# Cross attention's opening: first masks as one row spread by TensorE, constant products ahead of the first key product, loads in another order

### What does this kernel compute?

```python
q = split_heads(x @ wq.T + bq)          # x is the layer-normed input
k = split_heads(y @ wk.T + bk)
v = split_heads(y @ wv.T + bv)
scores = jnp.einsum('bhqd,bhkd->bhqk', q, k) / np.sqrt(D_K)
scores = scores + (1.0 - mask[:, None, None, :]) * -10000.0
attn = jax.nn.softmax(scores, axis=-1)
z = jnp.einsum('bhqk,bhkd->bhqd', attn, v)
return z.transpose(0, 2, 1, 3).reshape(b, -1, d) @ wo.T + bo
```

### Which lines change?

The masks of the first four batch rows come as one row of 1 x 1028 values on one partition. TensorE spreads each over the partitions by a product with a row of ones, into a bank that is free at the time, and ScalarE scales it into the addend (it was GpSimd in place). The other masks keep their way. TensorE begins with seven products of a tile of ones with itself, whose results nothing reads. One weight load moves from ScalarE's queue to SyncE's, and SyncE's loads have another order.

```diff
+    WARM = 7
+    def spread_bank(s):
+        return (turned, z)[s % 2]
     def masks_before(s):
-        return min(s, 2) + 1 if s < BG else 4 + min(s - BG, 1) if s < 2 * BG else 4 + s // BG
+        return 1 + min(s - BG, 1) if s < 2 * BG else 1 + s // BG
...
             for s in range(2):
-                pool.wait_ge(shared["mask_loaded"][s], 16)
-                scale_mask(s, 1)
                 pool.wait_ge(shared["keys_t_loaded"][s], 16)
                 subtract_last(s, 1)
...
-            pool.wait_ge(shared["mask_loaded"][2], 16)
-            scale_mask(2, 2)
...
+        def spread_mask(s):
+            if s >= 2:
+                pe.wait_ge(mask_scaled, s - 1)
+            else:
+                pe.wait_ge(shared["mask_loaded"][0], 16)
+            nc.tensor.matmul(spread_bank(s)[:, 0:KEYS], shared["ones"][0:1, 0:P],
+                             shared["mask_row"][0:1, s * KEYS:(s + 1) * KEYS], start=True, stop=True).then_inc(mask_spread, 1)
         if step.first:
+            pe.wait_ge(shared["minus_half_set"], 1)
+            for i in range(WARM):
+                nc.tensor.matmul(z[:, 0:P], shared["ones"][:, 0:P], shared["ones"][:, 0:P], start=True, stop=True)
             key(0)
...
             nc.tensor.transpose(front[:, 0:P], xn[:, 0, :], const["identity"]).then_inc(xn_turned, 1)
+            spread_mask(0)
             pe.wait_ge(xn_copied, 1)
             nc.tensor.matmul(front[:, P:2 * P], weight("xa_q"), xn_t[:, 0:P], start=True, stop=True).then_inc(q_product, 1)
+            spread_mask(1)
...
         if half == 0 and 0 <= p < B:
+            if p == 0:
+                pe.wait_ge(mask_scaled, BG - 1)
             turn(p, 0)
...
         if half == 1 and p < 0:
             key(p + 3)
+            spread_mask(p + 4)
         if half == 1 and p == TURN_REST:
             pe.wait_ge(xn_done, GROUPS)
+            pe.wait_ge(mask_scaled, BG)
...
+        def scale_mask(s):
+            act.wait_ge(mask_spread, s + 1)
+            nc.scalar.activation(mask_add[:, s * KEYS:(s + 1) * KEYS], spread_bank(s)[:, 0:KEYS], ACT.Identity,
+                                 bias=shared["masked_out"][:, 0:1], scale=-10000.0).then_inc(mask_scaled, 1)
+        if step.first:
+            scale_mask(0)
+            scale_mask(1)
+        if p == -2 and half == 1:
+            scale_mask(2)
...
             last.then_inc(exped, 1)
+        if p == -1 and half == 1:
+            scale_mask(3)
...
-                dve.wait_ge(mask_ready, masks_before(s))
+                if s < BG:
+                    dve.wait_ge(mask_scaled, s + 1)
+                else:
+                    dve.wait_ge(mask_ready, masks_before(s))
...
-            load_mask(0)
-            load_mask(1)
+            sp.dma_start(shared["mask_row"][:, :], mask[:, 0:BG * KEYS]).then_inc(mask_loaded[0], 16)
             sp.dma_start(x[:, D:].rearrange("p (n d) -> p n d", d=D), x_rows[:, 1:, :]).then_inc(x_rest_loaded, 16)
-            load_mask(2)
-            sp.dma_start(const_sb[:, 0:early_at], constants[:, 0:early_at]).then_inc(constants_loaded, 16)
             load_keys(BG)
-            load_mask(3)
+            load_mask(1)
+            sp.dma_start(const_sb[:, 0:early_at], constants[:, 0:early_at]).then_inc(constants_loaded, 16)
+            sp.dma_start(matrix_sb[:, output_at:first_width], matrices[:, output_at:first_width]).then_inc(rows_loaded, 16)
             load_keys(BG + 1)
...
+            nc.gpsimd.memset(ones[:, :], 1.0).then_inc(minus_half_set, 1)
+            nc.gpsimd.memset(masked_out[:, :], 10000.0).then_inc(minus_half_set, 1)
             nc.gpsimd.memset(minus_half[:, :], -0.5).then_inc(minus_half_set, 1)
-            pool.wait_ge(minus_half_set, 1)
+            pool.wait_ge(minus_half_set, 3)
...
-            act.dma_start(matrix_sb[:, output_at:first_width],
-                          matrices[:, output_at:first_width]).then_inc(rows_loaded, 16)
-
-            act.wait_ge(minus_half_set, 1)
+            act.wait_ge(minus_half_set, 3)
             nc.scalar.activation(table_probe[:, :], minus_half[:, 0:1], ACT.Exp)
```

More of the change, by code:

```diff
@@ L286, in cross_attention @@
      scored, maxed, exped, p_turned, p_copied, pv_done, inverted, own_inverted, z_collapsed, inv_spread, z_normed,
-     z_summed, o_product, x_biased, x_updated) = mem.sems(
+     z_summed, o_product, x_biased, x_updated, mask_spread, mask_scaled) = mem.sems(
          "xn_done xn_turned xn_copied q_product q_copied q_spread rest_spread bias_product bias_ready "
@@ L290, in cross_attention @@
          "scored maxed exped p_turned p_copied pv_done inverted own_inverted z_collapsed inv_spread z_normed "
-         "z_summed o_product x_biased x_updated")
+         "z_summed o_product x_biased x_updated mask_spread mask_scaled")
     def position(step):
@@ L352, in gpsimd @@
             if g.n >= 2:
-                pool.wait_ge(shared["mask_loaded"][g.n + 2], 16)
+                pool.wait_ge(shared["mask_loaded"][g.n], 16)
                 scale_mask(g.n * BG, BG)
@@ L362, in gpsimd @@
                 if n == 2:
-                    pool.wait_ge(shared["mask_loaded"][3], 16)
+                    pool.wait_ge(shared["mask_loaded"][1], 16)
                     scale_mask(BG, 1)
@@ L1919, in program @@
         table_probe = mem.sbuf("table_probe", [P, 1])
+        ones = mem.sbuf("ones", [P, P])
+        masked_out = mem.sbuf("masked_out", [P, 1])
         keys_t = mem.sbuf("keys_t", [P, B * KEYS])
@@ L1923, in program @@
         KEY_PIECES = [(s, 1) for s in range(BG)] + [(n * BG, BG) for n in range(1, GROUPS)]
-        MASK_PIECES = [(0, 1), (1, 1), (2, 2)] + [(n * BG, BG) for n in range(1, GROUPS)]
+        MASK_PIECES = [(n * BG, BG) for n in range(GROUPS)]
         keys_t_loaded = [mem.sem(f"keys_t_loaded{i}") for i in range(len(KEY_PIECES))]
@@ L1954, in program @@
                  for i, k in enumerate(("xa", "sa", "cm", "bi", "wa", "gelu", "moe"))]
+        shared.update(ones=ones, masked_out=masked_out, minus_half_set=minus_half_set)
         shared["bi_negated"] = mem.sbuf("bi_negated", [P, 2])
@@ L1985, in program @@
             shared["mask"] = xa_mem.sbuf("mask", [P, B * KEYS])
+            shared["mask_row"] = xa_mem.sbuf("mask_row", [1, BG * KEYS])
             xa, end = cross_attention(nc, xa_mem, shared, bank, t_xa, norms[0], norms[1])
@@ L2045, in _ @@
             sp.dma_start(const_sb[:, early_at:], constants[:, early_at:]).then_inc(params, 16)
-            load_mask(0)
+            sp.dma_start(shared["mask_row"][:, :], mask[:, 0:BG * KEYS]).then_inc(mask_loaded[0], 16)
+            sp.dma_start(x[:, D:].rearrange("p (n d) -> p n d", d=D), x_rows[:, 1:, :]).then_inc(x_rest_loaded, 16)
+            load_keys(BG)
             load_mask(1)
-            sp.dma_start(x[:, D:].rearrange("p (n d) -> p n d", d=D), x_rows[:, 1:, :]).then_inc(x_rest_loaded, 16)
-            load_mask(2)
             sp.dma_start(const_sb[:, 0:early_at], constants[:, 0:early_at]).then_inc(constants_loaded, 16)
-            load_keys(BG)
-            load_mask(3)
+            sp.dma_start(matrix_sb[:, output_at:first_width], matrices[:, output_at:first_width]).then_inc(rows_loaded, 16)
             load_keys(BG + 1)
@@ L2055, in _ @@
             load_keys(BG + 2)
-            load_mask(4)
-            load_mask(5)
+            load_mask(2)
+            load_mask(3)
             sp.dma_start(matrix_sb[:, first_width:], matrices[:, first_width:]).then_inc(rest_loaded, 16)
```

### What does the profiler show before the change?

One profiled execution on the slowest core, in us unless ns is written; L12 is line 12 of the kernel. 1 busy time (PEld: TensorE's weight loads), 2 busy tenths in 40 slices (PEclk: granted clock), 3 DMA queues, 4 the chain that ended last, 5 costly groups with the idle time before them and its releaser, 6 DMA issues.

```text
span 177.3 us, 4849 instructions; the slowest of 8 cores (174.8 to 177.3 us)
## 1 busy us (share of the span) xinstructions
PE 145.7 (82%) x1608; PEld 111.7 (63%) x1608; DVE 139.2 (79%) x544; ACT 110.8 (62%) x345; POOL 67.0 (38%) x104
## 2 busy tenths in 40 slices
PE   0569899999999988577669879899777698889993
PEld 0337677776777756455538556568656487769992
DVE  1375876997898885688796999999999957579894
ACT  0343788889889988266763455556577684585540
POOL 0327290456570210633452222148993445410000
PEclk9999999999999999999996999999999969999999
DMA  4799999998100000000000000000000000000011
GB/s 101 205 299 211 228 321 343 237 221 260 43 0 6 0 0 4 2 4 2 0 4 0 6 0 0 2 4 4 0 0 4 0 4 2 2 0 4 0 30 31
DMA packets 5368, 11.43 MB, mean 64 GB/s; under 512 B 608, under 2 KB 3552, under 8 KB 5216
## 3 DMA queue, kind: packets, MB, share of 16 engines
q1 hardware_dynamic: 4336, 10.34, 21.2%
q10 hardware_dynamic: 1008, 0.79, 1.9%
HBM read 10.86 MB, written 0.26 MB: 63 GB/s over the span
## 4 chain that ended last, share of the span: by engine, by line
PE 51%; DVE 27%; issue 8%; ACT 6%; POOL 3%; DMA 2%; DVEq 0%; ACTq 0%; POOLq 0%
PE all_banks L405 9%; PE all_banks L517 6%; PE all_banks L419 5%; PE all_banks L502 5%; PE all_banks L1836 5%; DVE attention_k_blocks L789 4%; PE all_banks L1850 4%; PE all_banks L484 3%; PE all_banks L1580 2%; DVE attention_shifted L1057 2%; DMA all_keys_t<-in_ctx_t_dram 2%; PE all_banks L1569 2%; ACT attention_v_blocks L977 2%; ACT gelu_hidden L1598 1%; DVE attention_maxima L1052 1%
## 5 line engine op out<-in xcount | busy, mean ns | idle before, releaser
L547 ACT ACTIVATE xa_probs<-xa_masked,xa_neg_max 128x257 f32<-128x257 f32 x64 | 31.8, 502 | 3.3 <-DVE xa_neg_max L564 3.3
L564 DVE CUSTOM_DVE_ANT_0 xa_masked<-all_banks,xa_mask 128x257 f32<-128x257 f32 x64 | 24.4, 420 | 7.9 <-PE all_banks L517 7.7
L536 ACT ACTIVATE xa_probs_t<-all_banks 128x512 f32<-128x512 f32 x32 | 18.9, 591 | 9.9 <-PE all_banks L405 9.3
L405 PE MATMUL all_banks<-all_constants,xa_probs 128*128 128x128 f32 x128 | 21.1, 289 | 1.1 <-ACT xa_probs_t L536 1.0
L405 PEld LDWEIGHTS all_banks<-all_constants,xa_probs 128*128 128x128 f32 x128 | 14.7, 147 | 5.2 <-issue 4.4
L419 PE MATMUL all_banks<-all_keys_t,all_matrices 128*128 128x257 f32 x32 | 12.0, 462 | 5.6 <-DMA all_keys_t<-in_ctx_t_dram 5.6
L789 POOL TENSOR_TENSOR attention_k_blocks<-attention_k_t,all_constants 128x256 f32<-128x256 f32 x16 | 11.1, 715 | 11.1 <-ACT attention_k_t L961 11.1
L517 PE MATMUL all_banks<-xa_k_t,xa_q_blocks 32*128 32x257 f32 x128 | 12.5, 462 | 2.3 <-DVE xa_neg_max L564 1.4
L381 POOL TENSOR_TENSOR xa_own_inv<-xa_inv_den,all_constants 128x512 f32<-128x512 f32 x4 | 4.2, 1049 | 25.6 <-DVE xa_inv_den L702 25.6
L1836 PE MATMUL all_banks<-late_x_t,all_matrices 128*128 128x256 f32 x40 | 11.9, 388 | 0.5 <-ACT moe_gate L1865 0.5
L547 ACT ACTIVATION_READ_ACCUMULATOR xa_probs<-xa_masked,xa_neg_max 128x1 f32 x64 | 12.3, 193 | 0.0
(11 more groups left out here) (242 smaller groups left out, 390.5 us busy)
## 6 DMA issues: line engine op xcount, KB each, us to landing
all_matrices<-in_matrices_dram SPq DMA_DIRECT2D x1, 2756.5 KB, 20.4
all_keys<-in_ctx_rows_dram SPq DMA_DIRECT2D x4, 512.0 KB, 18.0
all_keys_t<-in_ctx_t_dram SPq DMA_DIRECT2D x3, 514.0 KB, 11.8
xa_mask<-in_mask_dram SPq DMA_DIRECT2D x3, 514.0 KB, 17.3
all_keys_t<-in_ctx_t_dram ACTq DMA_DIRECT2D x4, 128.5 KB, 7.4
all_rows<-in_rows_dram SPq DMA_DIRECT2D x1, 384.5 KB, 14.3
xa_mask<-in_mask_dram SPq DMA_DIRECT2D x2, 128.5 KB, 6.9
xa_mask<-in_mask_dram SPq DMA_DIRECT2D x1, 257.0 KB, 9.5
```

What stands on the lines that cost most here:

```text
L405: mm = nc.tensor.transpose(turned[:, at:at + P], probs[s % 2][:, 2 * part + i, c * P:(c + 1) * P], const["identity"])
L536: nc.scalar.activation(probs_t[s % 2][:, 2 * part:2 * part + 2, :, :].rearrange("p i c k -> p (i c k)"), turned, ACT.Copy).then_inc(p_copi ...
L547: last = nc.scalar.activation(probs[s % 2][:, i, :], masked[s % 2][:, i, :], ACT.Exp, bias=neg_max[:, s, i:i + 1], scale=-1.0, accum_out=d ...
L564: nc.vector.tensor_tensor_reduce(masked[s % 2][:, i, :], scores[i][:, 0:KEYS], mask_add[:, s * KEYS:(s + 1) * KEYS], 1.0, BIG, ALU.add, AL ...
```

### How fast was the old version?

| | |
|---|---|
| time, median of 3 runs | 179.72 us (179.26 to 180.23) |
| the profiled execution | 179.05 us |
| its span, slowest core (core 7) | 177.3 us |
| spans of the 8 cores | 174.8 to 177.3 us |
| TensorE busy | 145.7 us (82%) |
| VectorE busy | 139.2 us (79%) |
| ScalarE busy | 110.8 us (62%) |
| GpSimd busy | 67.0 us (38%) |
| chain that ended last, by engine | PE 51%, DVE 27%, issue 8%, ACT 6% |

### What was predicted before the run?

The prediction took TensorE's half-rate chain in the slowest core's opening as the bound: 3.7 us won, 1.2 back for mask products, 1 for VectorE, 0.5 gained from loads, so 2.0 us, 179.7 to 177.7 us, range 175.9 to 179.6.

### What happened to the run time?

New time over old: 1.0087, so slower.

| | before | after |
|---|---|---|
| time, median of 16 runs each | 179.74 us (177.34 to 181.0) | 180.82 us (179.57 to 182.12) |
| ratio to before | | 1.0087, 95% interval 1.0051 to 1.0122 |
| the profiled execution | 179.05 us | 181.01 us |
| its span, slowest core | core 7, 177.3 us | core 4, 179.1 us |
| first key product starts, mean of 8 cores | 4.67 us | 4.88 us |

The three rows on starts are read from each core's timeline: the start of its first key product and of the three transposes of the remaining queries, a point behind the opening where all cores run at the high rate or reach it within 2 us.

A forecast was written before the change was run, and what follows sets the result against it.

The forecast's parts named there:

- The chain in the opening is TensorE's, and it runs at half rate.: Opening of cross attention, slowest core: 12.40 to 17.60 us nearly all TensorE; eight score products take 1.24 us, later 0.72.
- The constant products make the rate rise some microseconds earlier, and the 7.5 us of low-rate chain halve: 3.7 us.: Seven constant products before the first key product raise TensorE's rate earlier; low-rate pieces from 8.79 to 17.60 us save 3.7 us.
- Four mask products of 0.60 us, half of them hidden: 1.2 us back.: On TensorE in the opening: four added mask products at full rate, 2.4 us, about half in existing gaps, cost 1.2 us.
- The first keys land 0.5 us earlier without the mask loads.: First transfers: without broadcast mask loads the first keys, 4.30 us in the chain, come earlier, counted as 0.5 us gained.
- VectorE takes back 1 us of a faster opening.: Ahead of the query transposes: waiting for normalised rows, 1.82 us on core 2 before, takes 1 us off the gain.
- the forecast's terms for TensorE and VectorE: Opening: 3.7 us won by the higher rate, less 1.2 us for mask products, less 1 us taken by VectorE.
- What is won or lost in the opening reaches the end.: After the opening: TensorE follows without a break from 20 to 60 us, so the 2.0 us won should reach the end.
- The other side: Opening: low rate, four mask products at 1.20 us half hidden, score waits; 2.4 us less 0.5 gives 181.6 us; slower 0.11.

### Why was the prediction wrong?

The prediction was 177.7 us (175.9 to 179.6), faster than the 179.7 us of before; the kernel took 180.8 us. TensorE has two rates here: at the low one its products take about twice their later time (1.24 us for eight score products, 0.72 at the high one). The main cause: the four mask products are one partition high, and in these runs work of that height neither raised TensorE's rate nor held it. So 18 of the 32 on the eight cores, all four on three cores, took 1.22 us each, and the products around them stayed at the low rate for longer. Made 128 partitions high and otherwise left alone, they gave a time ratio to the kernel before of 0.9969 (0.9922 to 1.0015) instead of 1.0087 (1.0051 to 1.0122); loaded by broadcast as before, with all else of the change kept, 1.0013 (0.997 to 1.0056). With no constant products in either kernel, height alone took the stretch from the first key product to the query transposes from 15.98 to 13.18 us (means of eight cores).

- *"The chain in the opening is TensorE's, and it runs at half rate."* Right. On the slowest core of before 12.40 to 17.60 us of the chain were nearly all TensorE, at 1.24 us for eight score products that later took 0.72.
- *"The constant products make the rate rise some microseconds earlier, and the 7.5 us of low-rate chain halve: 3.7 us."* This step failed. In the changed kernel five of eight cores rose by 5.7 us and were low again by about 12 us; three, among them the slowest, rose only at 20 to 21 us, where seven of the eight cores of before had risen by about 18.6 us. The constant products were worth 0.75 us in the mean between first key product and query transposes (15.98 us without them, 15.23 with them), and 0.8 us where no mask products stood between (14.04 before, 13.22 with constant products and broadcast masks, which also had the new order of loads). A rate so won does not last by itself: with broadcast masks the three cores that rose early were low again by 10 us too.
- *"Four mask products of 0.60 us, half of them hidden: 1.2 us back."* The size failed, by the rate and by what follows from it. With them put back to broadcast loads the same stretch was 2.0 us shorter. On the slowest cores: at the low rate the first added 0.6 us (from the first query transpose's start to the query product 0.88 us before, 1.50 after), the second and third fell almost wholly into waits that were there before, and the fourth added 1.3 us (start of the second score products to the first probability transposes: 2.18 us before, 3.48 after). Hiding two of four was right. What the forecast had no term for is that these products keep the rate from rising: on the slowest core TensorE was busy for 11.8 of the 12 us from 8 to 20 us, against 9.6 before, and rose 2 us later (at about 20 us).
- *"The first keys land 0.5 us earlier without the mask loads."* They did not: the first key product started at 4.88 us in the mean, 4.67 before. With the loads in the old order it was also 4.88 us, so the order does not matter; a core's start lay anywhere from 4.1 to 6.1 us over all the kernels.
- *"VectorE takes back 1 us of a faster opening."* The mechanism was right, and shows where the rate did rise: with full-height mask products six of eight cores waited again ahead of the query transposes for the normalised rows (0.85 to 1.22 us). A second limit had no term: seven cores waited there for what the fourth key product needs, five of them for the keys' transfer (0.7 to 2.6 us) and two by the profile for VectorE (0.93 and 3.17 us), and on two the rate fell back. With the rate raised the stretch was 12.72 us, 1.3 us shorter than before; the forecast's terms for TensorE and VectorE gave 1.5.
- *"What is won or lost in the opening reaches the end."* Right for the loss: the transposes started 1.4 us later in the mean, and the time rose by 1.6 us by the ratio (0.87% of 179.74; the two medians are 1.1 us apart). For a gain it is not shown: with full-height mask products they started 1.0 us earlier than before, and the ratio of 0.9969 has 1 inside its interval.
- *The other side, "the rate falls back or never rises, and the mask products stand in the chain: 181.6 us".* This came nearest, with a chance of 0.11: the rate fell back on five cores and did not rise before 20 us on three. Its price, 1.9 us over the kernel before, held a gain of 0.5 us from the loads that did not come, and it put the low rate down to the gap ahead of the first keys alone. The forecast treated the added products as work that would help the rate, without asking what kind of work they were.

The Trainium skill, "TensorE: Matmul & The Clock Gate", section "What's actually happening", says that the clock is set by how busy TensorE has been recently. The traces here agree for full-height products (of the 32 cores in the four kernels with full-height constant products 20 were high by 6 us), and mostly for idle time (after a wait of 2.60 us a key product took 1.20 us; after one of 3.17 us on another core 0.70). They differ for one-row products: seven constant products that took 3.35 us in all and were one row high left all eight first key products at 1.20 us or more, where full-height ones of the same duration gave 0.67 to 0.74 us on seven of eight in the kernel that differs by their height alone. The measurement decides: busy time in the profile is not by itself what raises the clock. Why the height matters is not shown; heights between 1 and 128 were not tried, apart from the 32-row score products that every kernel has.

### What carries over to other kernels?

A product with one partition of contraction is a cheap-looking way to spread a row, but while TensorE's rate is low it cost twice here: its own low-rate time, and the rate of what follows. If one must stand there, give it full height with a cleared tile (here a clearing on VectorE, for which the row's load waited), and make constant products full height too. Even so the change was only level with the kernel before (ratio 0.9969, 0.9922 to 1.0015): waits for the next keys and the normalised rows took part of what the higher rate gave. Judge such a change on the core that rises last, since a kernel on eight cores ends with its slowest, and look at durations for the first rise, as the granted clock read 1.00 before it.

### What did the runs show of the hardware that was not expected?

- Height decides: with no constant products in either kernel, one-row mask products left every core low in its second score product (1.24 us, at 12 to 14 us), 128-row ones had every core high there (0.72 us, at 10 to 13 us).
- The granted clock in the profile read 1.00 over 8 to 20 us on a core whose products took up to twice their high-rate time, and 0.53 and 0.50 on a core that had risen and fallen back.
- The same seven full-height constant products, 3.2 to 3.4 us of work, did not raise every core: 20 of 32 cores over four kernels had the high rate by 6 us.
- A one-row fp32 mask product of 257 columns was not shorter than a full-height one in the same place but longer: 1.22 against 1.06 us at the low rate, 0.70 against 0.60 at the high one. (Full-height key products of 257 columns also read 1.06 to 1.23 us at the low rate, by their place, so whether the height makes the difference is open.)
